# Gate and up products in rounded high and low parts, a feed-forward handed on by half batches, and new orders of work

## What was changed

Six things change together.

1. The gate and up products of batches 0 to 2 go from f32 to three products in the rounded format: high by high, high by low, low by high. The parts of the weights are made once (high on ACT, low on POOL), those of x2T in each batch (a second ACT copy, a subtraction on POOL). Batch 3 stays in f32.
2. Weighing, transposing, the down product, the last sum and the store go by half batches of 128 tokens (`hl`, `down`, `out` now have eight items). The three transposes of a half share a bank and one ACT copy.
3. Sums are written in place: x plus the output bias into xs, the result into x2.
4. Three stacks of K and of Q instead of four; those of batch 3 reuse the first ones.
5. Eight buffers of probabilities instead of four.
6. Every engine's order is new; on PE, bias:0 now stands ahead of q:0, and ten warming matmuls are run, not twelve.

```diff
-NSTACK = 4
+NSTACK = 3
-NWARM = 12
-NPAIR = 4
+NWARM = 10
+NPAIR = 8
...
-ON_POOL = {("weigh", 0), ("weigh", 1), ("weigh", 2), ("k", 2), ("k", 3), ("q", 2), ("q", 3)}
+ON_POOL = {("k", 2), ("k", 3), ("q", 2), ("q", 3)}
+
+IN_PARTS = {0, 1, 2}
...
     "tensor": """
-        k:0@0 xT:0@1 k:1@2 q:0@3 xT:1@0 v:0@1 q:1@0 v:1@1 max:0.0@2 max:0.1@4 k:2@0 max:0.2@2 max:0.3@6 v:2@1
...
-        o:2@5 x2T:1@4 u:7.0@6 u:7.1@6 low:1@7 glu0:1@6 glu1:1@7 x2T:2@0 o:3@1 low:2@0 glu0:2@1 hT:1@0 lT:1@2
-        glu1:2@3 x2T:3@4 down:0@5 low:3@1 lT:2@2 hT:2@0 glu0:3@3 down:1@1 glu1:3@3 down:2@2 lT:3@3 hT:3@0
-        down:3@0
+        k:0@0 xT:0@1 bias:0@2 q:0@1 v:0@2 k:1@0 v:1@1 max:0.0@4 max:0.1@2 xT:1@0 v:2@6 max:0.2@0 max:0.3@4
...
+        attn:3.7@4 u:6.0@6 u:6.1@6 u:7.0@0 u:7.1@0 glu0:1@1 x2T:2@0 glu1:1@2 o:3@3 hl:0@0 low:2@1 hl:1@3
+        glu1:2@0 glu0:2@1 x2T:3@2 down:0@3 down:1@2 hl:2@4 glu0:3@5 low:3@4 hl:4@0 hl:3@1 glu1:3@6 down:2@1
+        down:3@3 hl:5@0 down:4@2 hl:6@7 down:5@6 hl:7@7 down:6@0 down:7@1
...
     "gpsimd": """
-        consts ones zero:0 ln1:0 zero:1 ln1:1 zero:2 zero:3 minus:1 minus:3 minus:2 ln1:2 k:2 ln1:3 k:3 q:2
-        q:3 xo:0 xo:1 ln2:0 xo:2 weigh:0 ln2:1 xo:3 ln2:2 weigh:1 ln2:3 weigh:2
+        ones ln1:0 zero:0 ln1:1 minus:2 zero:1 minus:1 zero:2 ln1:2 xo:0 k:2 consts q:2 k:3 xo:1 ln1:3 q:3
+        ln2:0 xo:2 x2T:0 wflo:0 ln2:1 x2T:1 ln2:2 weigh:0 xo:3 weigh:1 x2T:2 ln2:3 weigh:2 weigh:3 weigh:4
+        weigh:5
...
+        def wait_stack(engine, filled, b):
+
+            if b < NSTACK:
+                engine.wait_ge(filled[b], 1)
+            else:
+                engine.wait_ge(t_ready, PAIRS * (b - NSTACK + 1))
...
+                if name == "wflo":
+                    pool.wait_ge(wf_hi_ready, 1)
+                    pool.tensor_tensor(wf_lo[:], wf[:, :, 0:2 * EF], wf_hi[:].bitcast(F32), ALU.subtract).then_inc(wf_parts, 1)
+                    pool.wait_ge(wf_parts, 1)
+                if name == "x2T":
+                    wait_freed(pool, "x2T", b)
...
+                    pool.tensor_tensor(x2T_lo[:, b % 2], x2T[:, b % 2], x2T_hi[:, b % 2].bitcast(F32), ALU.subtract)\
+                        .then_inc(x2T_parts, 1)
...
+                if name == "wfhi":
+                    act.wait_ge(wf_in, 16)
+                    act.copy(wf_hi[:], wf[:, :, 0:2 * EF]).then_inc(wf_hi_ready, 1)
...
+                    if name == "x2T" and b in IN_PARTS:
+                        act.copy(x2T_hi[:, b % 2], work[bank][:])
                     act.copy((xT if name == "xT" else x2T)[:, b % 2], work[bank][:]).then_inc(work_free[bank], 1)
...
-                    dve.tensor_tensor(res[:, b % 2], work[bank][:], x2[:, b], ALU.add).then_inc(work_free[bank], 1)
+                    dve.tensor_tensor(x2[:, of, t], work[bank][:, 0], x2[:, of, t], ALU.add).then_inc(work_free[bank], 1)
...
-                        ins = product(dst[:].rearrange("p o f -> p (o f)"),
-                                      lambda k: x2T[:, b % 2, k, t * P:(t + 1) * P], lambda k: wf[:, k, 0:2 * EF])
+                        tokens = slice(t * P, (t + 1) * P)
+                        wide = dst[:].rearrange("p o f -> p (o f)")
+                        if b in IN_PARTS:
+                            pe.wait_ge(wf_parts, 1)
+                            pe.wait_ge(x2T_parts, b + 1)
+                            terms = [(left, right, k) for left, right in ((x2T_hi, wf_hi), (x2T_hi, wf_lo), (x2T_lo, wf_hi))
+                                     for k in range(KT)]
+                            for n, (left, right, k) in enumerate(terms):
+                                ins = pe.matmul(wide, left[:, b % 2, k, tokens], right[:, k], start=(n == 0),
+                                                stop=(n == len(terms) - 1))
+                        else:
+                            ins = product(wide, lambda k: x2T[:, b % 2, k, tokens], lambda k: wf[:, k, 0:2 * EF])
                     ins.then_inc(work_ready[bank], 1)
...
+                if name == "hl":
+                    of, t = b // 2, b % 2
+                    wait_weighed(pe, b)
+                    flat_dst = dst[:].rearrange("p h s -> p (h s)")
                     for k in range(EF // P):
...
+                        pe.transpose(flat_dst[:, k * P:(k + 1) * P], hid[:, of % 2, t, k * P:(k + 1) * P], ident[:])
+                    pe.transpose(flat_dst[:, EF:EF + P], lw[:, of % 2, t], ident[:]).then_inc(work_ready[bank], 1)
...
+                    pe.matmul(dst[:, 0], hlT[:, b % 2, 0], wd[:, 0], start=True, stop=False)
+                    pe.matmul(dst[:, 0], hlT[:, b % 2, 1], wd[:, 1], start=False, stop=False)
+                    pe.matmul(dst[:, 0], hlT[:, b % 2, 2], lb[:], start=False, stop=True).then_inc(work_ready[bank], 1)
```

More of the change, by code:

```diff
@@ L51 @@
-        o:2@5 x2T:1@4 u:7.0@6 u:7.1@6 low:1@7 glu0:1@6 glu1:1@7 x2T:2@0 o:3@1 low:2@0 glu0:2@1 hT:1@0 lT:1@2
-        glu1:2@3 x2T:3@4 down:0@5 low:3@1 lT:2@2 hT:2@0 glu0:3@3 down:1@1 glu1:3@3 down:2@2 lT:3@3 hT:3@0
-        down:3@0
+        k:0@0 xT:0@1 bias:0@2 q:0@1 v:0@2 k:1@0 v:1@1 max:0.0@4 max:0.1@2 xT:1@0 v:2@6 max:0.2@0 max:0.3@4
+        q:1@7 max:0.4@0 max:0.5@2 xT:2@6 k:2@4 max:0.6@0 max:0.7@6 q:2@5 max:1.0@0 max:1.1@2 mrow:0@4 k:3@6
+        max:1.2@0 max:1.3@4 attn:0.0@2 attn:0.1@6 max:1.4@0 attn:0.2@2 max:1.5@4 attn:0.3@6 attn:0.4@0
@@ new lines @@
+        max:1.6@2 max:1.7@6 u:0.0@4 max:2.0@0 attn:0.5@2 u:0.1@4 attn:0.6@6 max:2.1@2 attn:0.7@0 mrow:1@5
+        xT:3@4 max:2.2@6 u:1.0@5 u:1.1@5 attn:1.0@0 attn:1.1@2 max:2.3@6 q:3@4 max:2.4@0 max:2.5@2 o:0@5
+        attn:1.2@0 attn:1.3@6 max:2.6@2 v:3@4 attn:1.4@0 max:2.7@6 max:3.0@2 u:2.0@5 max:3.1@0 attn:1.5@6
+        u:2.1@5 mrow:2@4 max:3.2@2 attn:1.6@6 x2T:0@0 u:3.0@1 attn:1.7@2 max:3.3@4 attn:2.0@6 low:0@0
+        attn:2.1@2 max:3.4@4 attn:2.2@6 u:3.1@1 attn:2.3@2 attn:2.4@4 max:3.5@6 u:4.0@0 u:4.1@0 max:3.6@2
@@ L54 @@
+        attn:2.5@4 max:3.7@6 o:1@1 attn:2.6@2 attn:2.7@4 mrow:3@6 glu0:0@7 u:5.0@1 u:5.1@1 attn:3.0@2
+        attn:3.1@4 attn:3.2@6 glu1:0@0 attn:3.3@2 attn:3.4@4 x2T:1@1 o:2@6 low:1@7 attn:3.5@0 attn:3.6@2
+        attn:3.7@4 u:6.0@6 u:6.1@6 u:7.0@0 u:7.1@0 glu0:1@1 x2T:2@0 glu1:1@2 o:3@3 hl:0@0 low:2@1 hl:1@3
+        glu1:2@0 glu0:2@1 x2T:3@2 down:0@3 down:1@2 hl:2@4 glu0:3@5 low:3@4 hl:4@0 hl:3@1 glu1:3@6 down:2@1
+        down:3@3 hl:5@0 down:4@2 hl:6@7 down:5@6 hl:7@7 down:6@0 down:7@1
     """,
@@ L55 @@
     "scalar": """
[L56 to L60, removed]
+        biases c:0 xT:0 k:0 q:0 qhi:0 norm1:1 k:1 v:0 xT:1 v:1 norm1:2 v:2 q:1 xT:2 k:2 mrow:0 q:2 k:3
@@ L61 @@
+        attn:0.0-4 norm1:3 attn:0.5-6 mrow:1 attn:0.7 xT:3 attn:1.0-1 q:3 attn:1.2-3 wfhi:0 attn:1.4 v:3
+        norm2:0 attn:1.5 mrow:2 attn:1.6 x2T:0 attn:1.7 attn:2.0-2 low:0 attn:2.3-6 mrow:3 attn:2.7 glu0:0
+        norm2:1 attn:3.0-1 exps:0 attn:3.2 glu1:0 x2T:1 attn:3.3-7 low:1 norm2:2 glu0:1 x2T:2 hl:0 low:2
+        glu1:1 hl:1 exps:1 glu0:2 glu1:2 x2T:3 exps:2 hl:2 low:3 glu0:3 exps:3 hl:3 glu1:3 hl:4 hl:5 hl:6
+        hl:7
     """,
     "vector": """
-        minus:0 ln1:0 norm1:0 ln1:1 k:0 k:1 q:0 q:1 max:0.0 ln1:2 max:0.1-2 ln1:3 max:0.3-7 max:1.0-7 bias:0
@@ L64 @@
[L64 to L67, removed]
+        minus:0 ln1:0 norm1:0 ln1:1 bias:0 k:0 q:0 k:1 max:0.0 ln1:2 max:0.1-4 q:1 max:0.5-7 ln1:3 max:1.0-7
+        max:2.0 u:0 max:2.1-2 u:1 max:2.3-5 o:0 ln2:0 max:2.6-7 max:3.0-2 u:2 max:3.3-4 u:3 max:3.5-7 o:1
@@ L68 @@
+        route1:0 ln2:1 u:4 glu0:0 u:5 route2:0 route3:0 glu1:0 o:2 ln2:2 u:6 u:7 route1:1 glu0:1 route2:1 o:3
+        ln2:3 glu1:1 norm2:3 route3:1 route1:2 route2:2 route3:2 glu0:2 glu1:2 route1:3 route2:3 down:0
+        glu0:3 down:1 route3:3 down:2 weigh:6 glu1:3 weigh:7 down:4 down:3 down:5 down:6 down:7
     """,
     "gpsimd": """
-        consts ones zero:0 ln1:0 zero:1 ln1:1 zero:2 zero:3 minus:1 minus:3 minus:2 ln1:2 k:2 ln1:3 k:3 q:2
-        q:3 xo:0 xo:1 ln2:0 xo:2 weigh:0 ln2:1 xo:3 ln2:2 weigh:1 ln2:3 weigh:2
+        ones ln1:0 zero:0 ln1:1 minus:2 zero:1 minus:1 zero:2 ln1:2 xo:0 k:2 consts q:2 k:3 xo:1 ln1:3 q:3
@@ L72 @@
+        ln2:0 xo:2 x2T:0 wflo:0 ln2:1 x2T:1 ln2:2 weigh:0 xo:3 weigh:1 x2T:2 ln2:3 weigh:2 weigh:3 weigh:4
+        weigh:5
     """,
     "sync": """
-        x:0 wq x:1 c:1 wv khi:0 klo:0 qlo:0 c:2 x:2 khi:1 klo:1 x:3 c:3 wf obias qhi:1 qlo:1 khi:2 outs klo:2
-        khi:3 klo:3 qhi:2 mstack:0 qlo:2 qhi:3 qlo:3 mstack:1 mstack:2 mstack:3 out:0 out:1 out:2 out:3
+        x:0 wk wq wo obias x:1 wv c:1 khi:0 klo:0 qlo:0 c:2 x:2 khi:1 klo:1 c:3 wf x:3 qhi:1 qlo:1 mstack:0
+        qhi:2 khi:2 klo:2 qlo:2 mstack:1 khi:3 klo:3 qhi:3 qlo:3 mstack:2 outs mstack:3 out:1 out:2 out:4
@@ L76 @@
+        out:3 out:5 out:0 out:6 out:7
     """,
@@ L113, in xattn_moe_kernel @@
     WEIGHTS = {name: (n, slice(n * D, (n + 1) * D)) for n, name in enumerate(("wk", "wq", "wv"))}
+    WEIGHED = {n: (who, turn) for who, engine in enumerate(("gpsimd", "vector"))
```

(152 more changed lines are left out.)

2 lines of the change are left out of this document (1 added, 1 removed).

## What the kernel has to compute

```python
h = layernorm(x)                                  # 4 x 256 x 256
Q, K, V = h @ Wq.T + bq, ctx @ Wk.T + bk, ctx @ Wv.T + bv
attn = softmax(Q K^T / 4)                         # per batch and head, 256 x 256
x = x + (attn V) @ Wo.T + bo
h = layernorm(x)
w = top-2 weights of softmax(h @ G)               # 4 x 256 x 8
gated = silu(h gate_w) * (h up_w)                 # 8 experts x 32 units = 256
out = sum over e of  w_e * (gated_e @ down_w_e + (h lora_A_e) @ lora_B_e)
x = x + out
```

## The kernel as it stood

| | us |
|---|---|
| time, median of 3 runs (lowest to highest) | 121.98 (121.36 to 122.61) |
| the profiled execution, its own time | 122.17 |
| its span in the trace | 120.1 |
| PE busy | 110.6 (92%) |
| PEld busy | 77.8 (65%) |
| DVE busy | 89.5 (74%) |
| ACT busy | 64.2 (53%) |
| POOL busy | 42.1 (35%) |
| PE's share of the chain that ended last | 71% |
| DVE's share of that chain | 15% |

### Its profile

One profiled execution on the slowest core, in us unless ns is written; L12 is line 12 of the kernel. 1 busy time (PEld: TensorE's weight loads), 2 busy tenths in 40 slices (PEclk: granted clock), 3 DMA queues, 4 the chain that ended last, 5 costly groups with the idle time before them and its releaser, 6 DMA issues.

```text
span 120.1 us, 2389 instructions
## 1 busy us (share of the span) xinstructions
PE 110.6 (92%) x844; PEld 77.8 (65%) x844; DVE 89.5 (74%) x182; ACT 64.2 (53%) x109; POOL 42.1 (35%) x71
## 2 busy tenths in 40 slices
PE   4969999998899889899999999999999999999680
PEld 4949887775676565466555764757566758686460
DVE  5375408999789989799998999967698794754511
ACT  0063841867640868975986666699753212413300
POOL 6985999763504260000810000537130725000000
PEclk9999999999999999999999999999999999999999
DMA  2954189999985100000000000000000000202012
GB/s 61 373 179 192 70 274 389 272 333 396 401 334 228 61 5 0 0 5 0 8 5 0 0 0 11 0 0 0 5 0 0 0 0 0 93 3 87 31 57 87
DMA packets 8739, 11.89 MB, mean 99 GB/s; under 512 B 856, under 2 KB 5272, under 8 KB 8728
## 3 DMA queue, kind: packets, MB, share of 16 engines
q1 hardware_dynamic: 7752, 10.69, 25.5%
q10 hardware_dynamic: 976, 1.05, 2.5%
HBM read 4.34 MB, written 1.05 MB: 45 GB/s over the span
## 4 chain that ended last, share of the span: by engine, by line
PE 71%; DVE 15%; POOL 4%; issue 4%; ACT 3%; POOLq 0%; DVEq 0%
PE unit L635 32%; PE unit L722 8%; PE unit L690 7%; DVE rowmax L562 7%; PE unit L709 6%; PE unit L731 4%; PE unit L652 3%; PE unit L764 2%; PE unit L766 2%; PE unit L765 2%; DVE xn L535 2%; ACT probs L470 2%; PE unit L750 2%; POOL qstack L397 2%; POOL vaug L401 1%
## 5 line engine op out<-in xcount | busy, mean ns | idle before, releaser
L562 DVE TENSOR_REDUCE rowmax<-unit 128x4 f32<-128x1024 f32 x32 | 37.4, 1211 | 3.1 <-PE unit L690 3.1
L470 ACT ACTIVATE probs<-unit 128x1024 f32<-128x1024 f32 x32 | 31.6, 1024 | 10.7 <-PE unit L709 10.1
L635 PE MATMUL unit<-wf,x2T 128*128 128x512 f32 (+1 forms) x64 | 19.4, 442 | 0.0
L722 PE MATMUL unit<-probs,vaug 128*32 128x256 f32 x256 | 16.7, 384 | 0.0
L709 PE MATMUL unit<-qstack,kstack 64*128 64x256 f32 x128 | 14.0, 312 | 0.9 <-DVE rowmax L562 0.6
L690 PE MATMUL unit<-kstack,qstack 63*128 63x256 f32 x128 | 13.1, 301 | 1.7 <-issue 1.0
L709 PEld LDWEIGHTS unit<-qstack,kstack 64*128 64x128 f32 x128 | 9.5, 185 | 7.4 <-ACT probs L470 2.9
L690 PEld LDWEIGHTS unit<-kstack,qstack 63*128 63x128 f32 x128 | 9.4, 185 | 6.3 <-issue 3.3
L635 PEld LDWEIGHTS unit<-wf,x2T 128*128 128x128 f32 x64 | 9.7, 190 | 5.2 <-issue 4.7
L261 POOL TENSOR_TENSOR hid<-hid,wexp 128x256 f32<-128x256 f32 x6 | 3.6, 615 | 24.4 <-DVE wexp L613 15.9
L722 PEld LDWEIGHTS unit<-probs,vaug 128*32 128x32 f32 x256 | 6.9, 109 | 5.7 <-issue 1.1
(11 more groups left out here) (78 smaller groups left out, 168.7 us busy)
## 6 DMA issues: line engine op xcount, KB each, us to landing
kstack<-k_hi SPq DMA_DIRECT2D x8, 256.0 KB, 3.4
qstack<-q_hi SPq DMA_DIRECT2D x6, 256.0 KB, 3.8
xs<-x SPq DMA_DIRECT2D x4, 256.0 KB, 3.7
kstack<-k_lo SPq DMA_DIRECT2D x4, 256.0 KB, 4.4
qstack<-q_lo SPq DMA_DIRECT2D x4, 256.0 KB, 3.6
out<-res SPq DMA_DIRECT2D x4, 256.0 KB, 2.1
cT<-ctxT SPq DMA_DIRECT2D x3, 256.0 KB, 3.9
wf<-wffn SPq DMA_DIRECT2D x1, 648.0 KB, 6.5
```

The costliest lines, as they stand in the source:

```text
L470: act.activation(probs[:, n % NPAIR], unit[PAIR[name, n] // 2][:], ACT.Exp, scale=SCALE).then_inc(exp_done, 1)
L562: dve.tensor_reduce(rowmax[:, b % 2, :, :, i].rearrange("p t j -> p j t"), unit[PAIR[name, n] // 2][:], AX.X, ALU.max)\
L635: ins = pe.matmul(dst, left(k), right(k), start=(k == 0), stop=(k == KT - 1))
L722: ins = pe.matmul(dst[QUAD * j:QUAD * (j + 1), i], vaug[:, of % 3, t, 4 * g + j], probs[:, n % NPAIR, j % 2, t], start=(t == 0), stop=(t = ...
```

## Timing with the edit

The kernel now needs 5.2% less time.

The changed kernel takes 115.67 us (median; 115.3 to 117.05) against 121.88: a ratio of 0.948, 95% interval 0.940 to 0.955. That is 6.2 us less, and inside the range given. The profiled execution is the one of 117.05 us: TensorE's granted clock in it was 0.50, the lower of its two levels, for most of the stretch from 37.5 to 41 us, while the other three took 115.3 to 116.0 us at a mean clock of 0.998.

What follows compares the result with a forecast made beforehand. The prediction took TensorE to bound the kernel, busy 110.6 of 120.1 us. Its terms summed as 122.0 - 2.6 - 2.0 - 0.4, about 117; it predicted 117.0 us, range 113.8 to 120.4.

Steps and rivals of the forecast that it cites:

- the gate and up products in parts: Gate and up products, batches 0 to 2: rounded parts save 0.43 us in each of six halves, 2.6 us in all.
- the tail by half batches: After 110 us: down products cover the waits, and last sum and store are half as large; about 2 us less.
- an earlier start: Start of the kernel: about 0.4 us gained, since the first variance stands ahead of a memset on POOL.
- a rounded matmul of 512 columns: Gate and up products: estimated 0.21 us for 512 columns, 1.3 us for the six of a half.
- the idle time of TensorE after 110 us: Tail of the kernel before: TensorE was said to stand for about 5.1 us of 11.
- five down products would cover the last halves' chain: Tail: by halves, five down products are left to cover waits for the last halves' activation, weighing, transposes and copies.
- little of the attention: Attention: little gain expected, since neither DVE's nor PE's work there shrinks; no size given.
- The way to slower: PE stands behind POOL parts in three batches (3 x 2.1 us), attention loses another microsecond: 124 us; slower by over 1%, 0.06.
- the estimate of 1.5: POOL's subtraction for each x2T: estimated 1.5 us, from 0.75 us for 256 elements a partition.

## Afterwards

### Why the prediction was right, and which of its terms were off

The time was forecast as 117.0 us and measured as 115.67, faster as forecast. The sum had three terms: 2.6 us for the gate and up products in parts, 2.0 for the tail by half batches, 0.4 for an earlier start. The shares measured are 1.6, 1.8 and 2.7, the last for all the new orders. That the total came out near is partly luck: one term was too large and another much too small.

**Main cause of the gain.** Between 8.4 us and the last down product TensorE stands only 2.1 us in all in the profile after, so the kernel ends when TensorE's work and waits end, and three parts of that stretch got shorter. (The chain followed back from the end does leave TensorE at 23.65 us, behind a wait of 0.4 us, and goes over ACT, POOL's clearing of the stacks and the load of x; but up to that wait TensorE works without a gap from 8.4 us.) The largest part is the new orders: with f32 products and whole batches put back together, and the new orders kept, the kernel took 119.62 us against 122.37 before, 2.7 us less (1.6 to 3.8 by the interval). Putting back whole batches alone cost 1.8 us (117.43 against 115.67). Putting back the f32 products alone cost 1.6 us (117.25).

**The gate and up products: right in kind, 0.7 to 1.0 us too large.** The forecast took 0.21 us for a rounded matmul of 512 columns, worked out from paired matmuls of 256 columns on half of the rows (0.12 us a pair in longer runs: twelve take 0.97 us, eight 0.73), and so 1.3 us for the six of a half, 0.43 us saved in each. The trace has 2.80 us for twelve, 0.233 each. All six halves take 8.78 us in parts and, in the same places with f32 put back, 10.71 us: 1.9 us less, or 0.32 a half. The whole stretch from the first of them to the last down product became 1.7 us shorter (41.10 against 42.79), and the time 1.6. In the steady run two weight loads occupy 0.42 of each 0.47 us; this fits a stream whose weight loads of 0.19 us each do not hide entirely behind the matmuls, but no run isolates it. In the pairs that the estimate was taken from, the loads overlapped with one another (128 loads of 185 ns in 9.4 us of busy time), so their spacing did not show it. The Trainium skill ("FP8 and Floating Point Precision", TensorE Precision Notes) counts four passes for true f32, the product of the low parts among them; three products are three quarters of that, an estimate of 1.30 us from 1.73. This case's trace has 1.39 to 1.60. The Trainium skill ("TensorE: Matmul & The Clock Gate", Back-to-back issue gap) gives about 131 ns a matmul for a sustained stream of weight loads and matmuls at 512 columns, and about 216 ns for an isolated one; the stream here had 233 ns for each, and the measurement decides.

**The half batches: right, 2.0 forecast and 1.8 measured.** One step was misread: the idle time of TensorE after 110 us was given as 5.1 of 11 us, but the last stretch of the table ran 0.9 us past the end, so it was 4.2 of 10.1. What the change closes is visible piece by piece: waits of 0.7 and 0.2 us for the last hidden units, a last sum of 0.42 instead of 0.69 us, and 2.2 instead of 2.6 us from the last sum's end to the program's end. That makes 1.6 us. The forecast that five down products would cover the last halves' chain held: after the last gate and up product TensorE works 8.8 us without a gap.

**The orders: this is the step that failed, 0.4 us forecast and 2.7 measured.** The forecast expected little of the attention "since neither DVE's nor PE's work there shrinks". The work indeed did not shrink (the row maxima keep DVE busy 37.4 us before and 37.7 after); its start moved and its waits closed. Both engines are nearly full there (DVE 9.66 and TensorE 9.86 us of a 10 us stretch before), so it counts when the shared stream of score products and row maxima begins, and whether each engine has other work while the other is late. The change starts the first row maximum at 17.5 us, not 19.2: the earlier variance on POOL brings TensorE's first transpose forward by 0.6 us, and the projection q:1 (1.73 us) and the transposes xT:1 (0.45 us) ahead of the first score products were moved behind them. With these two alone moved back ahead of the score products, the first row maximum started 3.6 us later, at 21.1 us, TensorE stood 1.8 us for one row maximum, and the kernel took 119.69 us. That is 4.0 us longer by the medians, but partly at a lower granted clock; at like clocks the two moves are worth 2.3 to 3.2 us. So the order of the start is not free, and weighs far more than the 0.4 us forecast.

How the 2.7 us divide is an estimate. With the f32 products put back and the new orders kept, at a clock of 1.00 throughout, the row maxima start 1.8 us earlier than in the kernel before and the last of them ends 2.75 us earlier. So some 1.8 us are gained ahead of the first row maximum and 0.9 between the first and the last, where TensorE's waits for row maxima, 0.8 us in all before, no longer appear. The feed-forward stages laid between are not the same in both, so this division is argued and not shown. The eight buffers of probabilities were not tried singly, since the new order issues up to eight score products ahead of the sums that use them (five before); nor were the three stacks, the sums in place or the orders of the other engines.

**The way to slower did not come.** The forecast feared that TensorE would stand behind POOL's subtractions, 3 x 2.1 us, and lose another microsecond to the three stacks and the early bias. The subtraction takes 1.30 us for each batch, a little under the estimate of 1.5, and TensorE never waits for it: the transposes of batch 2 end at 87.8 us, its low parts at 90.3, and its first gate and up product starts at 92.25 us. No wait names the three stacks. The bias takes 0.9 us of TensorE ahead of the first score product, which no wait can show; it stands where ACT copies the first transposed rows (9.11 to 9.69 us), a gap that a projection filled before. No run moves it alone.

### What to carry to other kernels

Where two engines are both nearly full, look at when their common stream begins and which independent work is kept to lay between its steps: moving one 1.7 us projection and 0.45 us of transposes from ahead of that stream to within it was worth 2.3 to 3.2 us here at like clocks, though no engine's work changed. Three rounded products in place of one f32 product saved less than a fifth of its time here (1.39 against 1.72 us, 1.60 against 1.91); take such a size from a record of the same shape, and compare records that stand in the same place. When part of a change is undone for a test, look at the waits before believing the time: a bank shared by accident cost 2.8 us and would have credited the halves with 4.5 us instead of 1.8. Look at the granted clock of each execution too: without it the move at the start would have been credited with 4.0 us.

### What the runs showed of the hardware that was not expected

Rounded matmuls of 512 columns on all 128 rows follow each other at 0.233 us, while eight of 256 columns on 63 rows, in two row groups, take 0.66 us: the second form moves more columns a microsecond, as its matmuls run in pairs. A subtraction of 512 elements a partition takes POOL 1.30 us and one of 1,024 elements 2.38 us, less for each element than the 0.75 us for 256 with a sum of x and bias would give. The granted clock differs between executions of one kernel: the changed kernel took 117.05 us where it was 0.50 for some 3.5 us, and 115.3 to 116.0 us where it was not.
